# Statistics and edge codes between the marks of a graph kernel, spare scatter places apart, a last pass that alternates

**Profile.** How to read it: one execution, slowest core, us unless ns; L and a number is a source line. 1 busy time by engine, 2 the same in 40 slices (tenths; PEclk the granted TensorE clock), 3 DMA queues, 4 the chain that set the end, 5 groups by cost and what they waited for, 6 DMA issues and landing times.

```text
span 2701.0 us, 32317 instructions
## 1 busy us (share of the span) xinstructions
PE 2541.9 (94%) x11598; PEld 1996.9 (74%) x11598; DVE 1265.8 (47%) x2433; ACT 782.4 (29%) x1372; POOL 1360.8 (50%) x1078
## 2 busy tenths in 40 slices
PE   6859799996999999999999999999999999999798
PEld 3337587784788787887788888877878788777586
DVE  6776767331331254255100110245444456777775
ACT  4542131120211213212211211333333334445442
POOL 5888788886777000000577500243444425666576
PEclk6559899998999999999999999999999999999799
DMA  6663533348421252263422322455555545566743
GB/s 199 165 123 35 97 52 58 62 82 101 74 57 32 79 172 83 78 222 131 152 79 85 103 81 77 143 158 164 160 158 163 160 147 165 171 195 207 185 131 121
DMA packets 186516, 331.52 MB, mean 123 GB/s; under 512 B 73144, under 2 KB 74024, under 8 KB 186374
## 3 DMA queue, kind: packets, MB, share of 16 engines
q1 hardware_dynamic: 102038, 236.92, 27.9%
q0 software_dynamic: 84160, 92.68, 17.9%
q10 hardware_dynamic: 176, 0.06, 0.0%
HBM read 241.10 MB, written 88.44 MB: 122 GB/s over the span
## 4 chain that ended last, share of the span: by engine, by line
PE 85%; DVE 7%; DMA 5%; issue 1%; ACT 1%; POOL 0%; DVEq 0%; ACTq 0%; SPq 0%; POOLq 0%
PE bank L1042 85%; DMA land<-atab 3%; DVE wide L1472 1%; DVE same L1345 1%; DVE partial L1446 1%; DVE split L1619 1%; DMA raw<-in_L_gnn_weight 1%; DVE acc L1603 1%; DMA raw<-in_L_gnn_W_neigh 0%; DVE acc L1516 0%; DVE counts L1528 0%; ACT key_row L861 0%; ACT wide L901 0%; DVE hT_lo L1463 0%; DVE before L1349 0%
## 5 line engine op out<-in xcount | busy, mean ns | idle before, releaser
L1042 PE MATMUL bank<-wide,hT_hi 128*128 128x512 f32 (+1 forms) x5440 | 1712.4, 396 | 44.1 <-DVE wide L1472 37.8
L1042 PEld LDWEIGHTS bank<-wide,hT_hi 128*128 128x128 f32 (+1 forms) x5440 | 1006.9, 187 | 284.8 <-DVE wide L1472 28.9
L1042 PE MATMUL bank<-wide,hT_lo 128*128 128x512 f32 (+1 forms) x2720 | 1069.3, 393 | 0.0
L823 POOL DMA_INDIRECT msg<-ytab,row_r x352 | 404.4, 1149 | 619.7 <-DVE split L1619 374.0
L1042 PEld LDWEIGHTS bank<-wide,hT_lo 128*128 128x128 f32 (+1 forms) x2720 | 508.8, 187 | 119.9
L1472 DVE TENSOR_TENSOR wide<-raw,wide 128x512 fp32r<-128x512 f32 x272 | 186.5, 703 | 517.8 <-ACT wide L901 517.7
L913 ACT ACTIVATE stage<-bank 128x512 f32<-128x512 f32 (+1 forms) x180 | 107.7, 598 | 676.6 <-PE bank L1042 669.0
L957 ACT ACTIVATE split<-msg,inv_r 128x512 fp32r<-128x512 f32 x352 | 247.5, 719 | 167.3 <-PE bank L1042 143.2
L788 POOL DMA_INDIRECT atab<-cnt_a,idx x157 | 265.1, 1689 | 55.2 <-issue 55.2
L1603 DVE TENSOR_TENSOR acc<-bank,acc 128x512 f32 x176 | 121.7, 691 | 321.0 <-PE bank L1042 320.1
L1619 DVE SCALAR_TENSOR_TENSOR split<-msg,inv_r,split 128x512 fp32r<-128x512 f32 x352 | 262.2, 745 | 12.0 <-ACT split L957 12.0
(11 more groups left out here) (192 smaller groups left out, 1642.6 us busy)
## 6 DMA issues: line engine op xcount, KB each, us to landing
ytab<-stage SPq DMA_DIRECT2D x144, 256.0 KB, 2.8
raw<-in_L_gnn_weight SPq DMA_DIRECT2D x128, 256.0 KB, 5.2
counts_raw<-atab SPq DMA_DIRECT2D x30, 640.0 KB, 4.7
land<-atab SPq DMA_DIRECT2D x30, 640.0 KB, 6.3
x<-acc SPq DMA_DIRECT2D x27, 512.0 KB, 5.0
atab<-zeros SPq DMA_DIRECT2D x20, 640.0 KB, 4.4
wtab<-zeros SPq DMA_DIRECT2D x2, 4096.0 KB, 17.7
raw<-wtab SPq DMA_DIRECT2D x32, 256.0 KB, 4.6
```

The lines of the kernel that those rows point to most:

```text
L823: pool.indirect_dma_start(out=msg[:, i % MSG_SLOTS, :], out_offset=None, in_=ytab[half], in_offset=bass.IndirectOffsetOnAxis(ap=row_r[:, t ...
L1042: return nc.tensor.matmul(o, l, r, start=start, stop=stop, **kw)
```

**Starting point.**

| what | before |
|---|---|
| time, median of 3 runs | 2701.66 us (2697.03 to 2708.05) |
| profiled execution | 2702.76 us, span 2701.0 us |
| TensorE (PE) busy | 2541.9 us, 94% |
| VectorE (DVE) busy | 1265.8 us, 47% |
| ScalarE (ACT) busy | 782.4 us, 29% |
| GpSimd (POOL) busy | 1360.8 us, 50% |
| mean granted clock of TensorE | 0.946 |
| chain that ended last | PE 85%, DVE 7%, DMA 5% |

**Computes.**

```python
edge_index = jnp.stack([src, dst])
h = jnp.maximum(_layernorm(x), 0.0)
x = x + h @ W.T + b0     # W: zeros(1024, 1024).at[src, dst].add(edge_weight)
h = jnp.maximum(_layernorm(x), 0.0)
x = x + two_sage_layers(h, src, dst)     # h @ W_self + mean over edges @ W_neigh + b, relu between
h = jnp.maximum(_layernorm(x), 0.0)
x = x + relu(gcn(h, src, dst))           # symmetric norm, self loops
h = jnp.maximum(_layernorm(x), 0.0)
x = x + gated_rgcn(h, src, dst, edge_type)   # 8 relations, tanh and gate
```

**Patch.** Marks, sums and the rest of a quad are a hardware loop for the first 12 quads only; the other 28 are written out, with work in between: the edge codes after quad 12, the count of quads after quad 15, the statistics of tile n after quad 18 + 2n, its scale and shift three quads later, and on ScalarE its square root and, for five tiles, the normalized tile. The copy of the last sums follows the last quad. The bias is added to the first two tiles ahead of the splits of W, and the second turn of h comes after the products of n = 0 and 1 with all four k. The first use of edges no longer waits for the edge weights. Spare places are 16 elements apart instead of one, and their zeroing is spread over 128 rows. In the last pass, additions of tiles 4 to 6 stand between the statistics of tiles 0 to 3.

```diff
+APART = 16
+SPARE = 4 * P * APART
+LOOPED = 12
+CODES_AT, QUADS_AT = LOOPED, LOOPED + 2
+FIRST_NORM_AT = {LOOPED + 6 + 2 * n: n for n in range(TILES)}
...
-            pool.iota(spare_i[:, :], pattern=[[P, 4]], base=0, channel_multiplier=1).then_inc(consts, 1)
+            pool.iota(spare_i[:, :], pattern=[[P * APART, 4]], base=0, channel_multiplier=APART).then_inc(consts, 1)
...
ScalarE:
+            for q in range(LOOPED, QUADS):
+                if q + 1 < QUADS:
+                    spread(q + 1, 1 - q % 2)
+                copy_row(q, q % 2)
+                if q - 2 in FIRST_NORM_AT:
+                    root_of_variance(0, FIRST_NORM_AT[q - 2])
+                if FIRST_NORM_AT.get(q - 4, TILES) < TILES // 2:
+                    first_h_tile(FIRST_NORM_AT[q - 4])
...
TensorE:
             for k in range(4):
-                if k == 3:
-                    for f in range(KF):
-                        turn(0, 1, f)
                 for n in range(2):
...
-                    if i == 0 and n == 3:
+                    if i == 0 and n in (2, 3):
                         for f in range(KF):
-                            turn(0, 2, f)
+                            turn(0, n - 1, f)
...
VectorE:
-            dve.wait_ge(edges_in, 16 * 12)
+            dve.wait_ge(edges_in, 16 * 9)
...
-            edge_codes()
-            dve.wait_ge(x_in, 16 * TILES)
-            for n in range(TILES):
-                take_moments(0, n)
-                if n:
-                    take_norm(0, n - 1)
-                if n == 1:
+            for q in range(LOOPED, QUADS):
+                if q + 1 < QUADS:
+                    mark(q + 1, 1 - q % 2)
+                take_sums(q, q % 2)
+                if q == CODES_AT:
+                    edge_codes()
+                if q == QUADS_AT + 1:
                     count_quads()
-            take_norm(0, TILES - 1)
+                if q in FIRST_NORM_AT:
+                    if FIRST_NORM_AT[q] == 0:
+                        dve.wait_ge(x_in, 16 * TILES)
+                    take_moments(0, FIRST_NORM_AT[q])
+                if q - 3 in FIRST_NORM_AT:
+                    take_norm(0, FIRST_NORM_AT[q - 3])
...
+            for n in range(2):
+                add_b0(n)
             sum_raw(0)
-            for j in range(1, 2 * 3):
+            for j in range(1, 2 * 4):
                 sum_raw(j)
                 split_wide_lo(j - 1)
-            split_wide_lo(2 * 3 - 1)
-            for f in range(KF):
-                turn_lo(0, 1, f)
-            for j in range(2 * 3, 2 * 4):
-                split_edge(j)
-            for n in range(TILES):
-                if n == 2:
+            split_wide_lo(2 * 4 - 1)
+            for n in range(2):
+                take_edge(0, n)
+            for n in range(2, TILES):
+                if n in (2, 3):
                     for f in range(KF):
-                        turn_lo(0, 2, f)
+                        turn_lo(0, n - 1, f)
+                add_b0(n)
                 take_edge(0, n)
...
                     take_norm(1, n - 1)
+                if n < H1_ROWS - 1:
+                    take_edge(last, H1_ROWS + n)
             take_norm(1, H1_ROWS - 1)
-            for n in range(H1_ROWS, TILES):
+            for n in range(2 * H1_ROWS - 1, TILES):
                 take_edge(last, n)
```

More of the change, by code:

```diff
@@ L31 @@
 TABLES = 2
-SPARE = 4 * P
+APART = 16
+SPARE = 4 * P * APART
 COLS = 5
@@ L402, in build @@
         edges_in = sem("edges_in")
+        edge_w_in = sem("edge_w_in")
         x_in = sem("x_in")
@@ L573, in _ @@
                 sp.dma_start(rows_i[:, 0, i, :], a[0:P * P].rearrange("(t p) -> t p", p=P)).then_inc(edges_in, 16)
-            sp.dma_start(rows_f[:, 0, 3, :], eweight[0:P * P].rearrange("(t p) -> t p", p=P)).then_inc(edges_in, 16)
+            sp.dma_start(rows_f[:, 0, 3, :], eweight[0:P * P].rearrange("(t p) -> t p", p=P)).then_inc(edge_w_in, 16)
             sp.wait_ge(consts, 3)
@@ L776, in _ @@
                 for tab, link in zip(tabs, added[name]):
-                    pool.dma_start(tab[tab.shape[0] - SPARE:].rearrange("(p c) o -> p (c o)", p=1), zeros[0:1, 0:SPARE]).then_inc(link, 16)
+                    pool.dma_start(tab[tab.shape[0] - SPARE:].rearrange("(p c) o -> p (c o)", p=P), zeros[:, 0:SPARE // P]).then_inc(link, 16)
             def scatter(name, q, val, first_col):
@@ L840, in _, with turned_rows @@
         def _(act):
-            def turned_rows(act, to, a):
+            def turned_rows(act, to, a, link):
                 full = FULL_COLS - P
-                act.dma_start(to[0:full, :], a[P * P:P * FULL_COLS].rearrange("(t p) -> t p", p=P)).then_inc(edges_in, 16)
-                act.dma_start(to[full:full + 1, 0:LAST_EDGES], a[P * FULL_COLS:].rearrange("(t p) -> t p", t=1)).then_inc(edges_in, 16)
+                act.dma_start(to[0:full, :], a[P * P:P * FULL_COLS].rearrange("(t p) -> t p", p=P)).then_inc(link, 16)
+                act.dma_start(to[full:full + 1, 0:LAST_EDGES], a[P * FULL_COLS:].rearrange("(t p) -> t p", t=1)).then_inc(link, 16)
             def spread(q, b):
@@ L970, in _ @@
             for i, a in enumerate((src, dst, etype)):
-                turned_rows(act, rows_i[:, 1, i, :], a)
-            turned_rows(act, rows_f[:, 1, 3, :], eweight)
+                turned_rows(act, rows_i[:, 1, i, :], a, edges_in)
+            turned_rows(act, rows_f[:, 1, 3, :], eweight, edge_w_in)
             spread(0, 0)
-            with act.Fori(0, QUADS // 2 - 1) as i:
+            with act.Fori(0, LOOPED // 2) as i:
                 for b in range(2):
@@ L977, in _ @@
                     copy_row(2 * i + b, b)
-            spread(QUADS - 1, 1)
-            copy_row(QUADS - 2, 0)
-            copy_row(QUADS - 1, 1)
-            for n in range(TILES):
-                root_of_variance(0, n)
-                if 1 <= n <= CHUNKS[0][1]:
-                    first_h_tile(n - 1)
+            for q in range(LOOPED, QUADS):
[6 more added lines that the diff above has]
+                    first_h_tile(FIRST_NORM_AT[q - 4])
             for f in range(KF):
                 turn_hi(0, 0, f)
-            for n in range(*CHUNKS[1]):
+            for n in range(TILES // 2, CHUNKS[1][1]):
                 first_h_tile(n)
-            for j in range(2 * 3):
+            for j in range(2 * 4):
                 split_wide_hi(j)
@@ L992, in _ @@
                 turn_hi(0, 1, f)
-            for j in range(2 * 3, 2 * 4):
-                split_wide_hi(j)
             for n in range(*CHUNKS[2]):
@@ L1071, in turn_edges @@
                     if i == 3:
-                        pe.wait_ge(edges_in, 16 * 12)
+                        pe.wait_ge(edge_w_in, 16 * 3)
                     mm(bank[:, at_col:at_col + P], rows_f[:, 0, rows, :], ident_f[:, :], True, True, is_transpose=True)
@@ L1198, in _ @@
             cast(0, 0)
-            with pe.Fori(0, QUADS // 2 - 1) as i:
+            with pe.Fori(0, LOOPED // 2) as i:
                 for b in range(2):
@@ L1202, in _ @@
                     sum_equal(2 * i + b, b)
[L1203 to L1206, removed]
+            for q in range(LOOPED, QUADS):
+                if q + 1 < QUADS:
+                    cast(q + 1, 1 - q % 2)
+                sum_equal(q, q % 2)
+                if q == QUADS_AT:
+                    count_quads()
             for f in range(KF):
@@ L1271, in _ @@
             V.tensor_copy(ident[:, :], ident_f[:, :]).then_inc(row_ready, 1)
-            V.tensor_copy(lane[:, :], spare_i[:, 0:1])
             link(V.tensor_copy(spare[:, 0, :], spare_i[:, :]))
+            link(V.tensor_scalar(lane[:, :], spare[:, 0, 0:1], 1.0 / APART, None, ALU.mult))
             V.tensor_scalar(spare[:, 1, :], spare[:, 0, :], float(NA), None, ALU.add)
@@ L1318, in edge_codes @@
                 V.tensor_scalar(quad_no[:, :], iota[:, 0:QUADS], 1.0, None, ALU.add).then_inc(tiles_marked, 1)
-                dve.wait_ge(idx_ready, 2 + QUADS)
-                V.tensor_copy(wsum_tail[:, :], wsum[:, TAIL_COL:USED_COLS]).then_inc(idx_ready, 1)
                 V.scalar_tensor_tensor(out=dst_tile[:, :], in0=dst_n[:, :], scalar=float(RELATIONS), in1=type_f, op0=ALU.mult, op1=ALU.add)
@@ L1500, in take, with add_b0 @@
                     V.tensor_tensor(acc[0:r, n, :], acc[0:r, n, :], land_rows[0:r, :], ALU.add).then_inc(b11_added, 1)
+            def add_b0(n):
+                r = ROWS[n]
+                dve.wait_ge(b0_in, 16)
+                dve.wait_ge(h0_ready, n + 1)
+                V.tensor_tensor(acc[0:r, n, :], acc[0:r, n, :], land_rows[0:r, :], ALU.add).then_inc(b0_added, 1)
             def take_edge(i, n):
@@ L1505, in take_edge @@
                 if i == 0:
-                    dve.wait_ge(b0_in, 16)
-                    dve.wait_ge(h0_ready, n + 1)
-                    V.tensor_tensor(acc[0:r, n, :], acc[0:r, n, :], land_rows[0:r, :], ALU.add).then_inc(b0_added, 1)
                     dve.wait_ge(b0_added, n + 1)
@@ L1633, in _ @@
             mark(0, 0)
```

(23 more changed lines are left out.)

**After the run.** Run time went down by 2.4%.

The kernel after takes 2631.7 us (median of 4 runs, 2629.7 to 2632.2), the kernel before 2699.35 us in the same comparison. The ratio is 0.9758, with a 95% interval of 0.9732 to 0.9783: 67.7 us faster, which is outside the range of 2668 to 2698 us.

The account below looks back on a forecast made before the run. Bound in the first 360 us by a chain of short steps with no engine full, then by TensorE. Gains of 11, 4, 1, 4 and 0 make 20 us, less about 2, so 18: 2684 us, range 2668 to 2698.

Parts of the forecast that it names:

- moving these places apart: Spare places of the scatters: off the path, as scatters are paced by GpSimd; 0 us.
- the premise that the change acts in the first 360 us: First 360 us: short steps between VectorE, TensorE and ScalarE, no engine full; time won there should pass to the end.
- the load of counts of 19.69 us: At 608.54 us: count loads asked for earlier meet more scatter traffic, lose 15 us; 2716 us; slower by over 0.5%: 0.05.
- The sum of the first stretch: All gains before the loss at later joints, with the change acting in the first 360 us: 20 us.
- The start without the edge weights: Start of the kernel: not waiting for the edge weights gives 1 us.
- Half of VectorE's work that was moved in between the marks: While quads are marked: half of 23 us of codes, count and statistics hides; marks 12 us longer, 11 us won.
- The statistics out of the way: 156.69 to about 180 us, after the marks: 23 us of work leaves; 11 us won after marks lengthen by 12.
- the second turn of h moved out of the first products: First products, TensorE working 15.02 of 20 us at clock 0.83: second turn no longer in their middle, about 4 us won.
- Alternating additions and statistics in the last pass: Last pass, from 326.01 us: statistics hold up additions that free TensorE's banks; alternating wins about 4 us.
- The loss of 2 us at later joints: Later joints of the kernel: about 2 us of the 20 us won early is lost.

**Why the prediction was wrong.**

**The step that failed.** A scatter puts an addition that is not wanted on a spare place behind its table. The prediction put moving these places apart at 0 us, because they would lie off the path, as scatters are paced by GpSimd. That step failed: the places are the main cause of the outcome. With the spare places 16 elements apart and no rescheduling, the kernel before goes from 2694.7 to 2658.2 us, 36.5 us; with them side by side again and the rescheduling kept, the time is 2663.2 us instead of the 2631.7 of the kernel after, 31.5 us. The rescheduling alone is worth 31.6 us (2694.7 to 2663.2 us), where 18 us were forecast; the two add up to 68.1 us, next to 67.7 us measured for the whole change.

GpSimd's pace, one scatter every 1.85 us where nothing waits (609.00 and 610.85 us, in the kernel before), does set most scatters, but the price was paid by others. The last 25 scatters of weights, all of whose additions fall on 512 neighbouring words behind each of the two tables, landed slowly: GpSimd itself waited up to 9.22 us for them, and the loads that shared the DMA engines in those 60 us were slow as well. With these 25 scatters left out and nothing else changed, the kernel before took 2674.7 us, 20.0 us less; what makes up the rest of the 36.5 us, no run shows. With the step falls the premise that the change acts in the first 360 us: 36.3 us were won between 467 and 711 us, while TensorE multiplies by the edge counts.

The load queue and the scatter queue of the kernel before, 600 to 680 us (packets, MB, share of the time of 16 engines):

```profile
q1 hardware_dynamic: 2904, 9.40, 79.2%
q0 software_dynamic: 4240, 0.02, 10.2%
```

The same stretch of the kernel after:

```profile
q1 hardware_dynamic: 2318, 7.65, 31.9%
q0 software_dynamic: 4464, 0.03, 11.7%
```

A packet of the loads took 349 ns before (79.2% of 16 times 80 us, by 2904) and 176 ns after, at about the same size and with slightly more scatter packets beside it. With the spread alone and no rescheduling it took 164 ns in the same stretch (51.9%, 4046 packets). The price of the close additions shows in the packet time of the other queue, not in that of their own. At the end of that chain stands TensorE, whose wait for counts was 31.7 us before and is 1.4 us now, 30.3 of the 36.3 us won in this stretch. The rest goes with the clock: TensorE was granted 0.83 of full speed on average from 590 to 690 us before, and 1.00 after. From 620 to 630 us, within a wait of 12.72 us, it was at 0.50, the lower of its two levels (1.2 GHz), and from 640 to 650 us at 1.00, the upper (2.4 GHz). After each of the three longest waits the next 20 products took 6.37, 6.46 and 7.01 us, where 20 such products at 1.00 took 4.75: 5.6 us more in all.

```profile
590.00:690.00 100.00, 68.97 (x275) 54.95 (x274) 22.71 (x25) 9.50 (x11) 69.55 (x49) 0.83 0.83 118
```

(the kernel before; after, the same 100 us hold 98.59 us of TensorE's work in 465 matmuls)

**The slow load was seen, and read the wrong way.** The prediction quoted the load of counts of 19.69 us as a danger, which earlier arrival would make worse. A load of 640 KB that takes 20 us where the median of its kind is 6.3 asked for its cause: the scatters beside it were those that write to spare places, which the change moves apart. With the rescheduling alone and the places close, the three slow loads on the chain take 15.8 to 19.1 us at their earlier time, and TensorE waits 29.2 us for counts, against 31.7 before: arriving earlier changed little. The time given for this danger, 2716 us, does not follow from its terms either: if nothing is won at the marks, the other gains of 4, 1 and 4 us less 2 and less 15 leave a loss of 8 us, which from 2701.66 gives 2710 us.

**The sum of the first stretch was nearly right: 20 us forecast, 23.3 measured** by the end of the products with W_self (at 443.75 us in place of 467.00). Its terms missed by 1 to 4 us in both directions, so that the sum came so close is in part luck:
- The start without the edge weights was put at 1 us; the first mark of equal keys is at 17.72 us instead of 20.12, 2.4 us.
- Half of VectorE's work that was moved in between the marks (codes, counts, statistics) was to hide, and the marks to get 12 us longer: they take 145.5 us from first to last, and took 132.5, so 13 us longer. The size was right by luck, for it is not the statistics ahead of the marks that did it. With the five normalized tiles of ScalarE put behind the last quad, and the statistics, codes and counts left between the marks, the marks take 132.6 us, as before, and the products with W_self end 8.9 us earlier than in the kernel after. So VectorE's moved work cost the marks nothing; ScalarE's tiles cost them 13 us, as the next quad's diagonal, from which the marks are made, stands behind them on ScalarE.
- The statistics out of the way and the second turn of h moved out of the first products were put at 23 and 4 us; from the last mark to the long run of products (294 matmuls, at 203.93 us instead of 224.54) there are 40.8 us instead of 71.9, 31.1 us less. No run separates the two.
- Alternating additions and statistics in the last pass was put at 4 us; from that long run to the end of the products with W_self the lead grows by 2.7 us, from 20.6 to 23.3.

**The loss of 2 us at later joints did not come.** The 31.6 us of the rescheduling alone are 8 more than the first stretch shows. In the traces its lead grows between two turns of h from 26.8 to 34.5 us (711.14 and 1041.22 us before, 684.38 and 1006.76 us with the rescheduling alone), and between them the kernel before waits at 881 us for weights, 11.97 us in the chain against 6.38 with the rescheduling alone. Why that load was slow is not settled: with the spare places of the edge codes apart and nothing else changed the profile lacks the wait, yet the time is 1.0011 of before (0.9997 to 1.0026).

**What to carry to other kernels.**

Where a scatter has a place for what is not wanted, its indices should not sit on neighbouring words: four words of distance were worth nearly as much here as sixteen, and the price was paid by the loads that ran beside the scatter. A load that takes three times the median of its kind is a question to the trace before it is a term in a sum: look at what the other queue writes at that moment, and where to. Work moved into a loop of several engines can be free on one engine and dear on another, so each is to be tried by itself: here it was free on VectorE and cost 13 us on ScalarE, which feeds the marks.

**What the runs showed of the hardware that was not expected.**

Additions of 4 bytes each to words side by side made other transfers slow: loads' packets took 349 ns beside them, and 176 ns beside about as many scatter packets with the additions 64 bytes apart. In the rescheduled kernel TensorE's wait for counts was 29.2 us with the spare places 4 bytes apart, 3.3 us at 16 bytes and 1.4 us at 64 bytes. The Trainium skill, on its page "DMA: Bandwidth & Descriptors", section Specifications, says that a transfer of less than 512 B is done as read-modify-write. That holds for all of these scatters alike, so by it alone distance would make no difference; the runs, which decide, show that it does, and that it need not be anything like 512 B. Why neighbours cost so much is not shown here.

In these few runs the spread also steadied the time: with the rescheduling, four runs with the spare places apart lie within 2.5 us (2629.7 to 2632.2) and four with them close within 14.8 us (2655.2 to 2670.1); without it, four within 2.9 us (2656.4 to 2659.3) and seven of the kernel before, in the same comparison, within 7.8 us (2692.0 to 2699.7).
